# A seven-product second linear in a fused attention and 8-bit feed-forward kernel, with adding transfers and stores on ScalarE's queue

## The chip, the cores and the metric

The kernel runs on the 8 cores of one Trainium2 chip. Each core has its own engines (TensorE for matrix products, VectorE, ScalarE, GpSimd, which the profile calls POOL, and SyncE, which only issues transfers), its own SBUF and PSUM, and 16 DMA engines that the queues of SyncE, ScalarE and GpSimd share. Each core computes one of the 8 batch entries and the cores exchange nothing. The metric is the device time in microseconds of the slowest core.

## The reference

```python
# x: 8 x 4096 x 1024, R: 1024 x 1024, W1: 4096 x 1024, W2: 1024 x 4096
A = softmax(x R x^T + causal mask);  y = layernorm(x + A x)
def bitlinear(x, W, b):
    w_scale = clip(mean(abs(W)), 1e-5)
    Wq = clip(round(W / w_scale), -1, 1) * w_scale
    x_scale = clip(max(abs(x), rows), 1e-5)
    xq = clip(round(x * 127 / x_scale), -128, 127) * (x_scale / 127)
    return xq @ Wq.T + b
out = layernorm(y + bitlinear(gelu(bitlinear(y, W1, b1)), W2, b2))
```

Weights are -1, 0 or 1 times one scale per matrix, and activations are 8-bit integers times one scale per row, so both linears are products of small integers.

## The kernel before, in words

A core works on 32 tiles of 128 rows, in the order of `ORDER`: groups of four tiles, group 3 last. "Tile o" is the o-th in that order.

**Attention (tiles o = 0 to 31).** All of x is loaded to SBUF in bf16 (`enc_load`, 32 casting transfers on GpSimd's queue, at most 8 under way) and transposed on TensorE (L1044). For each group of four rows TensorE forms x R (L1078). For each tile it forms the scores in blocks of 512 columns (L1094), VectorE takes the maxima and copies the older blocks (L805, L808), ScalarE takes the exponentials (L694), TensorE transposes them (L1056) and multiplies by x into the two PSUM banks `pav` (L1119), and ScalarE divides by the row sum (L703, `rows_out`). The result is stored to HBM as `y1pre_h` by GpSimd's queue (L594), two SBUF buffers in turn. A tile needs 4 x (number of its last column block + 1) matmuls of 128x512, and 64 more where x R is formed.

**Weights, beside attention.** W1 and W2 come in 64 chunks of 128x1024 in f32 through four slots (`wslot`), loaded by SyncE's queue in one order (`weight_plan`). First ScalarE sums the absolute values of W1's 32 chunks (L644, phase one), then VectorE rounds W1 to -1, 0, 1 (L768, L770) while ScalarE sums W2 (phase two, 64 steps in turn), then VectorE rounds W2 (phase three). `w_due` spreads the steps over the tiles by their matmuls, and VectorE and ScalarE meet their steps at fixed places in each tile's program. A rounded chunk goes to one of three small buffers (`w8pairs`) and from there to HBM, so a slot is free once it is read.

**The feed-forward stage (tiles again, i = 0 to 31).** The queue of GpSimd loads y1pre and x of a tile (L577, L578); VectorE adds them (L847), ScalarE squares for the variance (L654), and VectorE normalises and rounds to 8 bits (`xprep_a`, `xprep_b`). TensorE transposes (L1151) and runs the first linear as eight groups of 8 matmuls (`mm1`, L1183), with four small matmuls for the bias per half (L1175). ScalarE takes the gelu (L740), VectorE the maximum of each 512 columns (L905), the scale and the 8-bit rounding (`quant_h`, L913), TensorE transposes the four quarters (L1151) behind the groups of the next tile, with the row scales behind the fourth (L1153), ScalarE copies them to bf16 (L672), and the second linear runs as two halves of 32 matmuls into `pav` (`mm2`, L1202), with two small matmuls for its bias (L1206). VectorE adds `pav` to y (L943), ScalarE squares (L752), GpSimd takes the inverse root (L620), VectorE normalises (L964), and GpSimd's queue stores (L626). TensorE's order is mm1 half, mm2 half of the tile before, and so on. Every engine runs its own program in order, held only by semaphores, so a wait holds everything behind it on that engine.

Of the kernel before, what the change touches and what calls it, by code (L numbers as in the profile page):

```python
# [8 lines left out]
F32 = mybir.dt.float32  # L9
# [3 lines left out]
I8 = mybir.dt.int8  # L13
# [16 lines left out]
NY = 6  # L30
# [71 lines left out]
def t_behind(i, sup):  # L102


    if i >= 1 and sup < 4:
        return [("h", i - 1, sup)]
    if sup == 5 and i + 1 < NT:
        return [("x", i + 1)]
    return []


class Chunk:

    def __init__(self, chunk, slot):
        self.chunk = chunk
        self.slot = slot
        self.readers = []
        self.nth = 0  # L120


def weight_plan():

    loads, steps = [], []
    count = {"sum": 0, "quant": 0}

    def load(chunk, slot):  # L130
        loads.append(Chunk(chunk, slot))
        return loads[-1]

    def step(kind, c):
        c.readers.append((kind, count[kind], len(steps)))
        steps.append((kind, count[kind], c))
        count[kind] += 1

    rows = []
    for n in range(32):  # L140
        rows.append(load(n, n % 4))
        step("sum", rows[-1])
    stay = {c.slot: c for c in rows[28:]}
    todo = list(range(28))
    sums = list(range(32, 64))
    k = 0
    for slot in range(4):
        step("quant", stay[slot])
        step("sum", load(sums.pop(0), slot))
    while todo:  # L150
        step("quant", load(todo.pop(0), k % 4))
        k += 1
        if len(sums) > 4:
            step("sum", load(sums.pop(0), k % 4))
            k += 1
    rows = []
    while sums:
        rows.append(load(sums.pop(0), k % 4))
        step("sum", rows[-1])
        k += 1  # L160
    for c in rows:
        step("quant", c)
    for n in range(32, 60):
        step("quant", load(n, k % 4))
        k += 1
    return loads, steps


W_LOADS, W_STEPS = weight_plan()
W_QCHUNK = [c.chunk for kind, _, c in W_STEPS if kind == "quant"]  # L170
W_PREV = []
_last = {}
for _c in W_LOADS:
    W_PREV.append(_last.get(_c.slot, [None])[-1])
    _last.setdefault(_c.slot, []).append(_c)
    _c.nth = len(_last[_c.slot])
W_MIXED = 32 + 64
W_PHASES = [(5, 13, 0, 32), (14, 22, 32, W_MIXED), (23, 27, W_MIXED, 128)]
SCALE_AT = (14, 23)
# [1099 lines left out]
```

## Time and profile before

| | |
|---|---|
| runs | 1706.11, 1707.26, 1845.78 us; median 1707.26 us |
| the profiled execution | span 1702.1 us on the slowest core (1693.2 to 1702.1 us over the cores); the page gives no other time for it, and the fastest run is 4.0 us longer than this span |
| busy | TensorE 1595.6 us (94%), VectorE 848.9 us, ScalarE 665.4 us, GpSimd 138.2 us |
| chain that ended last | TensorE 83%, DMA 8% |
| attention | to about 715 us, where ScalarE divides the last tile by its sum (L703) |
| feed-forward | from there to the end |

Busy time of TensorE is a sum of pipelined matmuls, so the table is read with the timeline: what counts is how far apart the starts of successive groups are, and where a row carries an idle time with the engine that ended it.

### The profile page before, as it was taken

The page shows a single profiled execution, that of the slowest core. Times are in us where ns is not written, and L with a number is a line of the kernel's source. Part 1 is how long each engine was busy: PE and PEld are TensorE (multiplying, and loading weights), DVE is VectorE, ACT ScalarE, POOL GpSimd, SP SyncE. Part 2 cuts the span into 40 slices and gives each one's busy share as a digit, 9 for nine tenths or more (in the row PEclk, how much of TensorE's full clock was granted, in tenths as well). Part 3 has the DMA queues.
Part 4 walks back from the last instruction along what each step waited for, and adds up shares of the span by engine and source line. Part 5 has one row for each costly group of instructions (what it writes and reads, how often), then busy time and mean ns, then how long its engine had stood idle before and what let it go on. Part 6 is the DMA issues. An engine that isn't in the chain of part 4 may idle for free.

```text
span 1702.1 us, 25447 instructions; the slowest of 8 cores (1693.2 to 1702.1 us)
## 1 busy us (share of the span) xinstructions
PE 1595.6 (94%) x8340; PEld 761.0 (45%) x8340; DVE 848.9 (50%) x1874; ACT 665.4 (39%) x1142; POOL 138.2 (8%) x238
## 2 busy tenths in 40 slices
PE   6599889999999996889999999999999999999995
PEld 3255444444445443334444444444444444444442
DVE  2233244554664632255655555565555556555542
ACT  1156543535423323334434343343434334343431
POOL 3100000000000000100100101010010101101000
PEclk9899989999999997899999999999999999999998
DMA  9955335665544418121111211111111111211000
GB/s 149 186 162 173 125 120 163 209 196 160 166 137 137 149 41 290 57 80 38 50 63 38 75 38 62 51 45 68 38 75 38 53 59 38 75 38 50 13 25 25
DMA packets 53778, 159.80 MB, mean 94 GB/s; under 512 B 6352, under 2 KB 14544, under 8 KB 53648
## 3 DMA queue, kind: packets, MB, share of 16 engines
q1 hardware_dynamic: 29232, 79.77, 15.2%
q0 software_dynamic: 24416, 78.39, 14.6%
q8 instruction: 70, 1.15, 0.3%
q14 instruction: 60, 0.49, 0.1%
HBM read 126.68 MB, written 41.94 MB: 99 GB/s over the span
## 4 chain that ended last, share of the span: by engine, by line
PE 83%; DMA 8%; issue 3%; ACT 3%; DVE 2%; POOL 1%; SPq 0%; DVEq 0%; ACTq 0%; POOLq 0%
PE bank L1183 26%; PE pav L1202 26%; PE bank L1094 10%; PE pav L1119 10%; PE bank L1078 5%; DMA big<-enc 3%; PE bank L1151 2%; DMA med<-enc 1%; DMA med<-w1t 1%; PE bank L1056 1%; ACT med L694 1%; PE bank L1175 1%; DMA y1pre_h<-med 1%; DMA med<-w2t 1%; PE pav L1206 1%
## 5 line engine op out<-in xcount | busy, mean ns | idle before, releaser
L1183 PE MATMUL bank<-big,med 128*128 128x512 fp8e4 x2048 | 478.8, 382 | 0.0
L1202 PE MATMUL pav<-big,med 128*128 128x512 fp8e4 x2048 | 452.3, 379 | 0.0
L740 ACT ACTIVATE big<-bank,stats 128x512 f32<-128x512 f32 x256 | 176.5, 691 | 550.0 <-PE bank L1183 550.0
L1202 PEld LDWEIGHTS pav<-big,med 128*128 128x128 bf16 x2048 | 199.0, 98 | 234.5
L1183 PEld LDWEIGHTS bank<-big,med 128*128 128x128 bf16 x2048 | 195.2, 98 | 223.8 <-issue 28.1
L905 DVE TENSOR_REDUCE stats<-big 128x1 f32<-128x512 f32 x256 | 175.2, 686 | 199.0 <-ACT big L740 198.2
L1094 PE MATMUL bank<-big,med 128*128 128x512 bf16 (+3 forms) x1152 | 254.4, 366 | 16.6 <-DVE med L805 14.2
L1119 PE MATMUL pav<-big,med 128*128 128x512 bf16 x1056 | 234.8, 381 | 19.1 <-ACT med L659 19.1
L672 ACT CAST med<-bank 128x1024 bf16<-128x1024 int8 x160 | 162.1, 1015 | 11.7 <-PE bank L1151 6.9
L1119 PEld LDWEIGHTS pav<-big,med 128*128 128x128 bf16 x1056 | 103.2, 98 | 140.4 <-issue 21.2
L1094 PEld LDWEIGHTS bank<-big,med 128*128 128x128 bf16 x1152 | 108.3, 99 | 120.6 <-issue 23.5
L805 DVE TENSOR_SCALAR_CACHE_REDUCE med<-bank 128x512 f32<-128x512 f32 x84 | 57.1, 689 | 115.7 <-PE bank L1094 112.6
L1078 PE MATMUL bank<-big,med 128*128 128x512 bf16 x448 | 100.8, 387 | 9.9 <-DVE big L790 9.9
L694 ACT ACTIVATE med<-bank,stats 128x512 bf16<-128x512 f32 (+3 forms) x60 | 35.7, 599 | 164.9 <-DVE stats L824 164.9
L913 DVE TENSOR_SCALAR big<-big,stats 128x1024 int8<-128x1024 f32 x128 | 95.6, 749 | 5.9 <-DVE stats L923 5.8
L659 ACT COPY med<-bank 128x1024 bf16<-128x1024 bf16 (+6 forms) x80 | 68.0, 862 | 58.2 <-PE bank L1056 57.9
L703 ACT ACTIVATE med<-pav,stats 128x1024 f32<-128x1024 f32 x32 | 35.4, 1105 | 133.8 <-PE pav L1119 99.4
L644 ACT ACTIVATE junk<-med 128x1024 fp8e4<-128x1024 f32 x64 | 67.5, 1054 | 51.6 <-DMA med<-w2t 38.9
L770 DVE SCALAR_TENSOR_TENSOR med<-med,stats 128x1024 fp8e4<-128x1024 f32 x64 | 82.2, 1285 | 6.7
L785 DVE CAST med<-bank 128x512 bf16<-128x512 f32 x59 | 40.6, 692 | 73.2 <-PE bank L1078 58.0
L1078 PEld LDWEIGHTS bank<-big,med 128*128 128x128 bf16 x448 | 44.2, 99 | 65.7 <-issue 15.4
L943 DVE SCALAR_TENSOR_TENSOR med<-pav,stats,med 128x1024 f32<-128x1024 f32 x32 | 41.1, 1284 | 61.0 <-PE pav L1206 61.0
(100 smaller groups left out, 1090.8 us busy)
## 6 DMA issues: line engine op xcount, KB each, us to landing
med<-w1t SPq DMA_DIRECT2D x60, 512.0 KB, 6.3
med<-w2t SPq DMA_DIRECT2D x60, 512.0 KB, 4.6
y1pre_h<-med POOLq DMA_DIRECT2D x32, 512.0 KB, 5.2
med<-y1pre_h POOLq DMA_DIRECT2D x32, 512.0 KB, 3.7
med<-enc POOLq DMA_DIRECT2D x32, 512.0 KB, 4.4
out<-med POOLq DMA_DIRECT2D x32, 512.0 KB, 3.0
big<-enc POOLq DMA_DIRECT2D x32, 256.0 KB, 16.5
w1q_h<-med SPq DMA_DIRECT2D x32, 128.0 KB, 4.2
```

Source lines behind the costliest of these rows:

```text
L644: q.activation(junk[:, :], wslot(c.slot), AF.Abs, saturate=False, accum_out=colab[j // 32][:, j % 32:j % 32 + 1]).then_inc(s_wabs, 1)
L659: q.copy(to, tbank(tb.slot[key])[:, 0:to.shape[1]]).then_inc(s_tc, 1)
L672: done = q.copy(to[:, 0:1024].rearrange("p (w r t) -> p w r t", w=2, r=4), b[:, 0:256].bitcast(I8).rearrange("p (w t r) -> p w r t", w=2, ...
L740: q.activation(hbig[:, 512 * sup:512 * (sup + 1)], bank[pf.slot[i, sup]][:, :], AF.Gelu, scale=s1c[:, i % 2:i % 2 + 1]).then_inc(s_g, 1)
L770: v.scalar_tensor_tensor(w8(j % 3), sl, wpt[w], w8(j % 3), ALU.is_gt, ALU.subtract, saturate=False).then_inc(s_wq, 1)
L905: v.reduce_max(habs[:, sup:sup + 1], hbig[:, 512 * sup:512 * (sup + 1)], axis=AXX, apply_absolute_value=True).then_inc(own.up(), 1)
L913: return v.tensor_scalar(hq8[:, 1024 * k:1024 * (k + 1)], hbig[:, 1024 * k:1024 * (k + 1)], ch, None, ALU.mult)
L1078: mm = t.matmul(ebank(m, e), Rsb(d)[:, 128 * e:128 * (e + 1)], efm(d, 512 * grp, 512 * (grp + 1)), start=(d == 0), stop=(d == 7))
L1094: mm = t.matmul(b[:, 0:w], encR(e)[:, 128 * (qi % 4):128 * (qi % 4 + 1)], efm(e, 512 * s, 512 * s + w), start=(e == 0), stop=(e == 7))
L1119: mm = t.matmul(pav[:, 512 * hf:512 * (hf + 1)], AT_sb(p)[:, 128 * n:128 * (n + 1)], etm(bb)[:, 512 * hf:512 * (hf + 1)], start=(last == 1 ...
L1183: mm = t.matmul(bank[pf.slot[i, sup]][:, :], xf[:, 128 * d:128 * (d + 1)], w1tb(d)[:, 512 * sup:512 * (sup + 1)], start=False, stop=(d == 7))
L1202: t.matmul(pav[:, 512 * hf:512 * (hf + 1)], hf_[:, 128 * c:128 * (c + 1)], w2tb(c)[:, 512 * hf:512 * (hf + 1)], start=(c == 0), stop=False)
```

## The change

- The second linear works on pairs of tiles. Each pair's 256 rows, 4096 hidden columns and 1024 output columns are cut in two each way, and seven products of 128x2048 by 2048x512 take the place of eight (the Winograd form of Strassen's scheme). The sums of activations S1 to S4 are made by VectorE in f16 (`fsums`), the sums of weights T1, T2, T3 and N4 by GpSimd in fp8 (`combine`), once, and stored to HBM beside the blocks; each product has 16 matmuls (`product`), and the results are put together by VectorE on the way from PSUM (`c11` to `c22_first`, `u2`, `u3`), by way of an f32 copy of the first product on ScalarE (`s1t`).
- The 32 pairs of small bias matmuls of the second linear, and the transposes of its row scales, go. The bias b2 is added to y by an adding transfer on GpSimd's queue (`b2_add`), and x is added to y1pre by another (`enc_add`), in place of VectorE's L847. Variances of the first normalisation come from VectorE's statistics instructions (`moments`) in place of ScalarE's square.
- Weights are rounded by a multiply to int8 and a limit to -1 and 1, into the chunk's own slot; the store is on GpSimd's queue, behind `combine` for W2, and a slot is free when its store has landed. The phases are at tiles 5 to 12, 13 to 20, 21 to 27 (before: 5 to 13, 14 to 22, 23 to 27).
- y1pre is stored from ScalarE's queue (`rows_store`), and loaded, and the output stored, from SyncE's. ScalarE's weight sums are spread between its copies. There are 8 y buffers in place of 6. R is loaded by casting transfers on GpSimd's queue, as before.

```diff
-    if i >= 1 and sup < 4:
-        return [("h", i - 1, sup)]
-    if sup == 5 and i + 1 < NT:
+    if i % 2:
+        if sup < 4:
+            return [("h", i - 1, sup)]
+    elif sup < 3:
+        return [("h", i - 1, sup + 1)] if i else []
+    if sup == 4 and i + 1 < NT:
         return [("x", i + 1)]
...
-W_PHASES = [(5, 13, 0, 32), (14, 22, 32, W_MIXED), (23, 27, W_MIXED, 128)]
+W_PHASES = [(5, 12, 0, 32), (13, 20, 32, W_MIXED), (21, 27, W_MIXED, 128)]
...
             for c, p in zip(W_LOADS, W_PREV):
                 if p is not None:
-                    kind, j, at_step = p.readers[-1]
-                    w_stores(W_QUANTS[at_step])
+                    kind, n = p.free
                     if kind == "sum":
-                        q.wait_ge(s_wabs, j + 1)
+                        q.wait_ge(s_wabs, n)
+                    elif kind == "hi":
+                        q.wait_ge(s_whi, n)
+                    else:
+                        q.wait_ge(s_wst[p.slot], 16 * n)
                 q.dma_start(wslot(c.slot), w_src(c.chunk)).then_inc(s_wld[c.slot], 16)
...
+            def combine(c):
+                def blk(name):
+                    n = 7 if name == "B12" else BLOCKS[name]
+                    return whole(c)[:, 256 * n:256 * (n + 1)].bitcast(F8)
+                for to, x, y in (("T1", "B12", "B11"), ("T3", "B22", "B12"), ("T2", "B22", "T1"),
+                                 ("N4", "B21", "T2")):
+                    if to in ("T2", "N4"):
+                        q.wait_ge(own.sem, own.n)
+                    q.tensor_tensor(blk(to), blk(x), blk(y), ALU.subtract, saturate=False).then_inc(own.up(), 1)
+                q.wait_ge(own.sem, own.n)
+            def w_store(j):
+                c = W_STORES[j]
+                q.wait_ge(s_wq, j + 1)
+                if c.chunk < 32:
+                    r, n = divmod(c.chunk, 4)
+                    q.dma_start(w1q_h[128 * r:128 * (r + 1), 512 * n:512 * (n + 1)],
+                                whole(c)[:, 0:512]).then_inc(s_wst[c.slot], 16)
+                else:
+                    combine(c)
+                    n = c.chunk - 32
+                    q.dma_start(w2q_h[:, 128 * n:128 * (n + 1), :].rearrange("b p c -> p b c"),
+                                whole(c)[:, 0:1792].rearrange("p (b c) -> p b c", b=7)).then_inc(
+                                    s_wst[c.slot], 16)
+            def enc_add(k):
+                q.wait_ge(s_y1ld[k % NY], 16 * (k // NY + 1))
+                q.dma_start(y1t(k % NY), enc[128 * ORDER[k]:128 * (ORDER[k] + 1), :],
+                            accum_op=ALU.add).then_inc(s_xin[k % NY], 16)
+            def b2_add(k):
+                q.wait_ge(s_xq, k + 1)
+                q.dma_start(y1t(k % NY), b2r_i[:, :], accum_op=ALU.add).then_inc(s_b2[k % NY], 16)
...
+            def rows_store(o):
+                j = o % 2
+                q.wait_ge(s_avfree, o + 1)
+                q.dma_start(y1pre_h[128 * ORDER[o]:128 * (ORDER[o] + 1), :], ost(j)).then_inc(s_ost[j], 16)
...
+            def fsums(p):
+                for name, x, op, y in (("S1", "A21", ALU.add, "A22"), ("S3", "A11", ALU.subtract, "A21"),
+                                       ("S2", "S1", ALU.subtract, "A11"), ("S4", "A12", ALU.subtract, "S2")):
+                    if name == "S1":
+                        v.wait_ge(s_tc, tc.index["h", 2 * p + 1, 3] + 1)
+                    if name == "S2":
+                        v.wait_ge(s_fsum, 4 * p + 1)
+                    if name == "S4":
+                        v.wait_ge(s_fsum, 4 * p + 3)
+                    v.tensor_tensor(fm(name), fm(x), fm(y), op).then_inc(s_fsum, 1)
...
+            for s in range(NP + 2):
+                a, b, p, done = 2 * s, 2 * s + 1, s - 1, 2 * s - 4
+                if s >= 2:
+                    mean_second(done)
+                    mean_second(done + 1)
+                if s < NP:
+                    xprep_b(b)
+                if s >= 2:
+                    var_second(done)
+                    var_second(done + 1)
+                if 1 <= s <= NP:
+                    fsums(p)
+                if s >= 2:
+                    final(done)
+                    final(done + 1)
+                if s < NP:
+                    red(a, 0)
+                    if a + 2 < NT:
+                        moments(a + 2)
+                if 1 <= s <= NP:
+                    c21_first(p)
+                if s < NP:
+                    red(a, 1)
+                    red(a, 2)
+                    quant_h(a)
+                if 1 <= s <= NP:
+                    c11(p)
...
-            for i in range(1, NT + 1):
-                for half in range(2):
-                    if i < NT:
-                        mm1(i, half)
...
+            for s in range(NP + 1):
+                a, b, p = 2 * s, 2 * s + 1, s - 1
+                if s:
+                    h_transp(a - 1, 0)
+                if s < NP:
+                    mm1(a, 0)
+                else:
+                    for sup in range(3):
+                        transp_behind(a, sup)
+                if s == 0:
+                    for n in range(len(pairs_of(NT - 1))):
+                        a_transp(NT - 1, n)
+                    av(NT - 1)
+                if s:
+                    product(p, "P1")
+                if s < NP:
+                    mm1(a, 1)
+                if s:
+                    product(p, "P2")
+                    product(p, "P6")
+                if s < NP:
+                    mm1(b, 0)
+                if s:
+                    product(p, "P5")
+                    product(p, "P7")
+                if s < NP:
+                    mm1(b, 1)
+                if s:
+                    product(p, "P3")
+                    product(p, "P4")
```

On TensorE, in the feed-forward stage: L1183 and L1343 are matmuls of the first linear (bank0 to bank3), L1202 and L1384 of the second (`pav`), L1175 and L1335 the bias of the first, L1206 that of the second, L1151 and L1310 transposes. Before, the second half of a tile's first linear and what follows it:

```order
L1183 MATMUL bank0<-big,med 128x512 x8
L1183 MATMUL bank1<-big,med 128x512 x8
L1151 MATMUL bank4<-med 128x128 x2
L1153 MATMUL bank4<-ident,med 128x128
L1183 MATMUL bank2<-big,med 128x512 x8
L1183 MATMUL bank3<-big,med 128x512 x8
L1202 MATMUL pav<-big,med 128x512 x32
L1206 MATMUL pav<-med 128x512 x2
```

The same place in the change, in the first tile of a pair:

```order
L1343 MATMUL bank0<-big,med 128x512 x8
L1310 MATMUL bank5<-med 128x128 x2
L1312 MATMUL bank5<-ident,med 128x128
L1343 MATMUL bank1<-big,med 128x512 x8
L1343 MATMUL bank2<-big,med 128x512 x8
L1343 MATMUL bank3<-big,med 128x512 x8
L1384 MATMUL pav<-big 128x512 x16
L1384 MATMUL pav<-big,med 128x512 x16
```

Two products of 16 (P2 and P6) stand where a half of 32 stood, and the bias rows are gone; over the four halves of a pair there are 16, 32, 32 and 32 matmuls where there were four times 32.

On VectorE, in the same stage, before: L857 and L859 finish a tile's variance, L962 and L964 normalise the output tile, L905 are maxima after the gelu, L919 to L923 the scale and L913 the 8-bit rounding that the transposes wait for.

```order
L857 SCALAR_TENSOR_TENSOR stats<-stats 128x1
L859 TENSOR_SCALAR stats<-stats 128x1
L962 TENSOR_TENSOR stats<-stats 128x1
L964 TENSOR_SCALAR med<-med,stats 128x1024
L905 TENSOR_REDUCE stats<-big 128x1 x4
L919 TENSOR_REDUCE stats<-stats 128x1
L921 TENSOR_SCALAR stats<-stats 128x1
L923 RECIPROCAL stats<-stats 128x1
L913 TENSOR_SCALAR big<-big,stats 128x1024
```

In the change: L1091 and L1094 finish an output tile's variance, L1035 are the sums S1, S3, S2, S4, L1101 and L1103 normalise, L1002 are the maxima (2048 columns, then 1024 twice), L955 to L962 the statistics of a coming tile.

```order
L1091 SCALAR_TENSOR_TENSOR stats<-stats 128x1
L1094 TENSOR_SCALAR stats<-stats 128x1
L1035 TENSOR_TENSOR med<-med 128x2048
L1035 TENSOR_TENSOR big<-big,med 128x2048
L1035 TENSOR_TENSOR med<-med,big 128x2048
L1035 TENSOR_TENSOR med<-big,med 128x2048
L1101 TENSOR_TENSOR stats<-stats 128x1
L1103 TENSOR_SCALAR med<-med,stats 128x1024
L1101 TENSOR_TENSOR stats<-stats 128x1
L1103 TENSOR_SCALAR med<-med,stats 128x1024
L1002 TENSOR_REDUCE stats<-med 128x1
L955 BN_STATS stats<-big 128x6
```

Four sums of 2048 columns, two normalisations and the statistics now stand between the variance and the last maxima of the pair's first tile; the rounding (L1010) comes ten rows further on.

On SyncE, in phase two, before: L553 loads a chunk, L539 stores a rounded one, and in brackets is what the row waits for (s_wabs: ScalarE's sum of the slot's last chunk; s_wq: VectorE's rounding).

```order
L553 DMA med<-w1t 128x1024
L553 DMA med<-w2t 128x1024 [waits s_wabs]
L539 DMA w1q_h<-med 128x512 [waits s_wq]
L553 DMA med<-w1t 128x1024
L553 DMA med<-w2t 128x1024 [waits s_wabs]
```

In the change (s_wst0 and s_wst2: the store out of slot 0 or 2 has landed):

```order
L574 DMA med<-w2t 128x1024 [waits s_wabs]
L574 DMA med<-w1t 128x1024 [waits s_wst2]
L574 DMA med<-w2t 128x1024 [waits s_wabs]
L574 DMA med<-w1t 128x1024 [waits s_wst0]
L574 DMA med<-w2t 128x1024 [waits s_wabs]
```

The stores have gone from this queue to GpSimd's, and a load of W1 waits for the landed store of the chunk that was in its slot, two rounded chunks earlier.

## Rows read from the trace of the kernel before

**Rows 1.** The page's first part: busy us (share of span) xinstructions of TensorE.

```profile
PE 1595.6 (94%) x8340; PEld 761.0 (45%) x8340; DVE 848.9 (50%) x1874; ACT 665.4 (39%) x1142; POOL 138.2 (8%) x238
```

**Rows 2.** Busy time by stretch: stretch, length, busy us (xinstructions) per engine, granted clock, DMA.

```profile
1000.00:1061.60 61.60, 61.60 (x310) 28.71 (x309) 35.03 (x84) 25.79 (x41) 6.79 (x12) 1.00 0.14 52
```

**Rows 3.** Timeline of TensorE, one feed-forward tile: start us, us, engine line op xcount.

```profile
1009.34 0.39 PE L1206 MATMUL pav<-med 4*128 4x512 bf16 x2
1009.36 0.59 PE L1175 MATMUL bank<-med 4*128 4x512 bf16 x4
1009.88 1.90 PE L1183 MATMUL bank<-big,med 128*128 128x512 fp8e4 x8
...
1017.45 0.38 PE L1151 MATMUL bank<-med,big 128*128 128x128 f32 x2
1017.67 0.22 PE L1153 MATMUL bank<-ident,big 128*128 128x128 bf16 x1
1017.73 7.07 PE L1202 MATMUL pav<-big,med 128*128 128x512 fp8e4 x32
1024.73 0.40 PE L1175 MATMUL bank<-med 4*128 4x512 bf16 x4
1025.06 3.63 PE L1183 MATMUL bank<-big,med 128*128 128x512 fp8e4 x16
```

**Rows 4.** Timeline of TensorE in attention: in brackets the idle time before and its releaser.

```profile
82.04 3.57 PE L1119 MATMUL pav<-big,med 128*128 128x512 bf16 x8 [17.85 <-ACT med L659]
...
88.86 2.32 PE L1119 MATMUL pav<-big,med 128*128 128x512 bf16 x10
...
663.24 3.57 PE L1094 MATMUL bank<-big,med 128*128 128x512 bf16 x8 [14.18 <-DVE med L805]
...
667.25 2.87 PE L1094 MATMUL bank<-big,med 128*128 128x512 bf16 x8
```

**Rows 5.** Timelines of GpSimd, ScalarE and VectorE: what lies behind those two waits.

```profile
68.25 1.06 POOL L594 DMA_DIRECT2D y1pre_h<-med  x2
...
80.31 1.11 ACT L703 ACTIVATE med<-pav,stats 128x1024 f32<-128x1024 f32 x1 [33.55 <-DMA y1pre_h<-med]
...
654.28 0.69 DVE L863 CAST med<-med 128x1024 bf16<-128x1024 f32 x1 [30.16 <-DMA med<-b2r_i]
```

**Rows 6.** DMA issues: out<-in, queue, xcount, KB each, median us from issue to landing.

```profile
med<-w1t SPq DMA_DIRECT2D x60, 512.0 KB, 6.3
...
med<-y1pre_h POOLq DMA_DIRECT2D x32, 512.0 KB, 3.7
med<-enc POOLq DMA_DIRECT2D x32, 512.0 KB, 4.4
out<-med POOLq DMA_DIRECT2D x32, 512.0 KB, 3.0
big<-enc POOLq DMA_DIRECT2D x32, 256.0 KB, 16.5
w1q_h<-med SPq DMA_DIRECT2D x32, 128.0 KB, 4.2
```

**Rows 7.** Groups by line: out<-in xcount, busy us, mean ns of one, idle before it.

```profile
L672 ACT CAST med<-bank 128x1024 bf16<-128x1024 int8 x160 | 162.1, 1015 | 11.7 <-PE bank L1151 6.9 <-PE bank L1153 4.8
...
L768 DVE TENSOR_SCALAR med<-med,stats 128x1024 fp8e4<-128x1024 f32 x64 | 48.1, 751 | 45.2 <-DMA med<-w1t 44.2 <-DVE stats L808 0.4
...
L847 DVE SCALAR_TENSOR_TENSOR med<-med 128x1024 f32<-128x1024 f32 x32 | 39.2, 1226 | 12.0 <-DMA med<-enc 8.7
L879 DVE TENSOR_REDUCE stats<-med 128x1 f32<-128x1024 f32 x32 | 39.0, 1220 | 3.3
...
L790 DVE COPY big<-bank 128x1024 bf16<-128x1024 bf16 x32 | 21.8, 687 | 15.1 <-PE bank L1044 14.8
```

**Rows 8.** Groups by line, GpSimd's two inverse roots, as in rows 7.

```profile
L582 POOL TENSOR_TENSOR stats<-stats 128x1 f32<-128x1 f32 x32 | 28.2, 881 | 259.4 <-DVE stats L859 259.4
...
L620 POOL TENSOR_TENSOR stats<-stats 128x1 f32<-128x1 f32 x32 | 17.9, 558 | 507.0 <-DVE stats L955 507.0
```

More of the change, by code:

```diff
@@ L118, in __init__ @@
         self.slot = slot
-        self.readers = []
         self.nth = 0
+        self.free = None
 def weight_plan():
[L127 to L139, printed above, removed]
+    loads, steps, stores = [], [], []
+    on_slot = [0] * 4
@@ new lines, in weight_plan, with load, store, sum_of @@
+    stored = [0] * 4
+    count = {"sum": 0, "q1": 0, "pair": 0}
+    nxt = [0]
+    def load(chunk, slot=None):
+        if slot is None:
+            slot = nxt[0] % 4
+            nxt[0] += 1
+        c = Chunk(chunk, slot)
+        on_slot[slot] += 1
+        c.nth = on_slot[slot]
+        loads.append(c)
+        return c
+    def store(c):
+        stored[c.slot] += 1
+        stores.append(c)
+        c.free = ("st", stored[c.slot])
+    def sum_of(c):
+        steps.append(("sum", count["sum"], c, None))
+        count["sum"] += 1
+        c.free = ("sum", count["sum"])
@@ L140, in weight_plan, with quant, pair @@
+    def quant(c):
+        steps.append(("q1", len(stores), c, None))
+        store(c)
+    def pair(lo, hi):
+        steps.append(("qa", len(stores), lo, hi))
+        steps.append(("qb", len(stores), lo, hi))
+        count["pair"] += 1
+        hi.free = ("hi", count["pair"])
+        store(lo)
+    kept = []
     for n in range(32):
-        rows.append(load(n, n % 4))
-        step("sum", rows[-1])
-    stay = {c.slot: c for c in rows[28:]}
+        kept.append(load(n))
+        sum_of(kept[-1])
@@ L156, in weight_plan @@
-    rows = []
+            sum_of(load(sums.pop(0)))
+    kept = []
     while sums:
[L158 to L170, printed above, removed]
+        kept.append(load(sums.pop(0)))
+        sum_of(kept[-1])
@@ L171 @@
+    pair(kept[0], kept[1])
+    pair(kept[2], kept[3])
+    for n in range(14):
+        lo = load(32 + n)
+        pair(lo, load(48 + n))
+    return loads, steps, stores, stored
+W_LOADS, W_STEPS, W_STORES, W_STORED = weight_plan()
 W_PREV = []
-_last = {}
+_on = {}
 for _c in W_LOADS:
-    W_PREV.append(_last.get(_c.slot, [None])[-1])
-    _last.setdefault(_c.slot, []).append(_c)
-    _c.nth = len(_last[_c.slot])
+    W_PREV.append(_on.get(_c.slot))
+    _on[_c.slot] = _c
 W_MIXED = 32 + 64
-W_PHASES = [(5, 13, 0, 32), (14, 22, 32, W_MIXED), (23, 27, W_MIXED, 128)]
@@ L179 @@
[L179 to L180 removed]
+W_PHASES = [(5, 12, 0, 32), (13, 20, 32, W_MIXED), (21, 27, W_MIXED, 128)]
+SCALE_AT = (13, 21)
 def w_due(o):
@@ L1213, in tensor_prog @@
+                if p == 0:
+                    t.wait_ge(s_w2[BLOCKS[b]], 32)
+                for c in range(16):
+                    mm = t.matmul(pav[:, 512 * half:512 * (half + 1)], fm(a)[:, 128 * c:128 * (c + 1)],
+                                  w2b(b, c), start=(first and c == 0), stop=(c == 15),
+                                  skip_group_check=not first)
+                mm.then_inc(s_pr, 1)
             t.wait_ge(s_idf, 1)
```

744 lines of the change are left out of this document (391 added, 353 removed), and 3 rows, old and new, of the table mm.

## The prediction

> **What bounds the kernel now.** I read the page first: TensorE is busy 94% of the span [rows 1]. Then one stretch of the feed-forward stage, two tiles long: TensorE is busy all of its 61.6 us at full granted clock, VectorE 35.0 and ScalarE 25.8 [rows 2]. So there an instruction taken from TensorE is worth its whole length, until another engine's order is late for it. Then TensorE's timeline, start to start [rows 3]: 32 matmuls of the second linear take 7.00 us (0.219 each), and the bias matmuls of both linears 0.54 where those of the first alone take 0.33. Last, the waits in attention: TensorE stands twice for long, 17.9 us before 82 us and 14.2 us before 663 us, and runs its next matmuls at half pace (8 in 3.57 us, where 0.219 each gives 1.75) [rows 4]. Behind the first stands ScalarE, which waits 33.6 us for a landed y1pre store; GpSimd could issue that store only at 68.3 us, after its 32 loads of x. Behind the second stands VectorE, idle 30.2 us for a bias load that GpSimd issues late [rows 5].
>
> The sum is made against the profiled span, 1702.1 us. The runs are 4.0 (fastest) and 5.2 us (median 1707.26) longer, so I add 5.
>
> **TensorE's saving.** 2048 matmuls of the second linear become 16 x 112 = 1792: 256 x 0.219 = 56.1 us. 32 bias pairs go: 32 x (0.54 - 0.33) = 6.7. 32 transposes of scales go, 0.06 each [rows 3]: 1.9. Together **64.7 us**, if nothing takes its place.
>
> **Does VectorE keep up?** A pair's step on TensorE is 16 groups of 1.75, 7 products of 3.50, 4 bias groups of 0.33, 8 transposes of 0.22 and 2 of 0.28: 55.8 us. I wrote the step down from its start, where the first transpose of the last pair's second tile goes out. The hard point is the first transpose of tile a's hidden rows, behind the first group of mm1(b, 0): by the same pieces TensorE wants it at 28.2 us. VectorE's way there:
> - ScalarE copies the third quarter behind its transpose at 6.4 us (1.0 each [rows 7]) and then squares two finished tiles, with a gelu between: done at about 10.6. VectorE stands until then, since the variance is ahead of the sums in its order.
> - Variance 0.6, then S1 to S4, two normalisations 2.1, maximum over 2048 columns 2.3, statistics 2.0, one onto-y step 0.75, two maxima 2.4, scale and first quarter rounded 1.7. Reductions go by 1.22 per 1024 columns, the others by 0.75 [rows 7].
>
> The sums are the unknown. No row has two 16-bit tensors. From below, a 16-bit copy takes 0.687 for 1024 columns, two columns a cycle; that makes 1.22 for 2048. From above, two f32 tensors take 1.226 for 1024 [rows 7]; that makes 2.3. I take 1.22, because the width of the operands is what the 16-bit row shares with the sums. Then the rounding is ready at 27.2, **1.0 us before TensorE wants it**; with 2.3 it is ready at 31.5, 3.3 late in each of 15 steps. The Trainium skill (VectorE: DVE Perf Modes, The perf-mode tier table) has two-tensor operations on 16-bit data at two per cycle, 1224 ns for 2048; by it the sum is as I take it, and no run here shows it yet.
>
> All other waits of TensorE in the step have 3 us or more: P5 to P4 each find their bank read out one group earlier, and tile b's rounding ends 3 us before the next step. I allow **3 us** over the stage for the thin margin.
>
> The loads of y have a longer way: output store, y1pre load, adding transfer, all before GpSimd's root for the next tile. Store 3.0 and load 3.7 [rows 6] bring them to 25.5 us, the root to 27.5; VectorE needs it at 30. The b2 addition is issued at about 12.5 (behind two roots) and must have landed at 22.4, where VectorE uses that y. An addition is bounded from below by the plain load of x, 4.4, and from above by the longest crowded load, 16.5 [rows 6]; since it reads what it adds to as well as its source, I take twice the plain one, 8.8, the row it is nearest to in kind. That is hidden by 1.1 us (2.1 with the margin above); uncovered, each us costs 15.
>
> **The end.** The last pair's products have no first linear between them: P2 waits for ScalarE's copy, P5 for VectorE's c11, 1.25 us each. I count **3 us** lost; what follows the last product is as long as before (add, square, root, normalise, store).
>
> **Attention, first wait.** The store now goes out on ScalarE's queue two tiles ahead of its wait; a tile takes 6.8 us there (82.0 to 88.9 [rows 4]). If it lands as the loads of x beside it do, in 16.5 [rows 6], 16.5 - 13.6 = 3 us remain; if sooner, nothing. Gain 17.9 + 1.8 (slow matmuls) - 3 = **16.7 us**.
>
> **Attention, second wait.** The bias load leaves SyncE's queue ahead of the weight loads. VectorE reaches the place at 654.3 - 30.2 = 624; TensorE stood from 649 [rows 4, 5]. New in front are the last weight store, a y1pre load, an x addition and the statistics: 8 + 3.7 + 8.8 + 2 = 22.5, so VectorE is back at 647. Gain 14.2 + 1.8 + 1.1 (the second slow group) less 2 for what I overlook: **15 us**.
>
> **Weights, phase two.** A slot now waits for its store. W1's rounded chunks use two slots in turn; one turn is a load of 6.3, rounding 1.6, a store of 4.2 [rows 6, 7] and 1.0 of issues: 13.1 us for two chunks. The plan allows, in tiles 13 to 20, 816 matmuls x 0.219 / 64 steps x 4 = 11.2. Twelve steady turns lose 23 us at most; nothing, if loads and stores are quicker with fewer in the queue. Already now VectorE stands 44.2 us here for W1's loads [rows 7] while TensorE goes on, because a tile's products with x cover the wait. So I take **6 us** lost. Phase three: 940 matmuls in tiles 21 to 27 allow 25.7 us per two pairs of chunks; load 6.7, roundings 3.3, the way to the next place 3.5, four subtractions 5 and store 6.9 make 25.4. Nothing lost, nothing to spare.
>
> Start of the feed-forward stage: the waits of before come back in another form (statistics of tile 2 need the adding transfer); counted at nothing. ScalarE's sums between copies and the earlier x transposes hide behind scores; if not, they stand in the range.
>
> **Sum.** 1702.1 - 64.7 + 3 + 3 - 16.7 - 15 + 6 = 1617.7; with 5, **1623 us**, 4.9% below the median.
>
> **Rivals.**
> - *VectorE's order is late.* The f16 sums go at one column a cycle, or the statistics are slower than a maximum. For: a margin of 1.0 us on some 20 instructions. Against: two columns a cycle in the 16-bit row. Time: 3.3 x 15 + 4.3 at the end = 54 more, 1677.
> - *The adding transfers are late.* GpSimd's addition of b2 holds VectorE at c21_first, and behind it the rounding that TensorE waits for. It costs nothing up to 10.9 us from issue to landing (the 22.4 - 12.5 and the margin), then 15 for each us. At 16.5, the row's upper bound: 84 more, 1707; from there on slower than before, and at 20 it is 1760. For: four additions per step go through the one queue where there was none. Against: the engines' share was 14% there [rows 2].
> - *The weights hold attention.* Phase two loses its 23 us, and phase three is over by 2.7 us in each of 8 turns, because subtractions and roundings hold each other up. Time: 17 + 22 = 39 more, 1662. Two rows point at the mechanism: the same root on GpSimd takes 0.88 us at one place and 0.56 at another [rows 8], beside different VectorE work. The Trainium skill (SBUF — State Buffer, two separate sides) has GpSimd and a VectorE operation that uses two ports, as the rounding does, exclude each other for a whole instruction; by that rule this rival is the likelier of the three, and the difference of the two rows agrees with it.
> - *More is gained:* the small waits of attention go too, 1595.
>
> **Chances.** Forecast 0.53 (its own range 1602 to 1648), weights 0.19, VectorE 0.14, transfers 0.10, more 0.04. The range leaves out the transfers and the ends: 1597 to 1690. This kernel's runs can tell about 2% from no change. Faster by over 2% (below 1673): forecast, weights, more, 0.76. Within 2%: VectorE and a third of the transfers, 0.17. Slower: 0.07.
>
> **What would show it.** The step: second linear of 112 matmuls per pair, starts of P1 to P1 55.8 us apart, no idle time before the transposes of hidden rows. The sums: near 1.22 us each. The b2 addition: under 10 us to landing. No wait of TensorE over 5 us near 64 to 82 and after the last x R; SyncE's waits on landed stores in phase two without idle TensorE. I am wrong if TensorE waits in each step: behind VectorE's rounding it is the first rival, with VectorE in turn idle for a transfer the second; and if attention ends later than 715 - 25 it is the third.

## The result, and the profile after

The changed kernel takes **1648.74 us** (median of 4 runs) beside 1707.04 for the one before: a ratio of 0.9656, 95% interval 0.964 to 0.9672. The prediction was 1623, range 1597 to 1690. The sign and the range held. One term of the sum failed by far: 6 us for phase two of the weights, where 53.5 were lost. Some runs here are disturbed and several per cent longer; all ratios leave them out.

The profile after, of the slowest core: the page's busy times, its chain of waits, and three groups by line (columns as in rows 7).

```profile
span 1647.1 us, 24787 instructions; the slowest of 8 cores (1632.7 to 1647.1 us)
...
PE 1541.8 (94%) x7988; PEld 736.5 (45%) x7988; DVE 922.7 (56%) x1787; ACT 641.1 (39%) x1062; POOL 242.5 (15%) x284
...
PE 80%; DMA 11%; DVE 3%; issue 3%; ACT 2%; DVEq 0%; POOL 0%; ACTq 0%; POOLq 0%; SPq 0%
...
L712 ACT ACTIVATE junk<-med 128x1024 fp8e4<-128x1024 f32 x64 | 67.6, 1056 | 170.4 <-DMA med<-w2t 155.3
...
L865 DVE TENSOR_SCALAR med<-med,stats 128x1024 int8<-128x1024 f32 x64 | 58.5, 913 | 88.3 <-DMA med<-w1t 72.9
...
L638 POOL TENSOR_TENSOR med<-med 128x512 fp8e4<-128x512 fp8e4 x64 | 72.8, 1145 | 123.9 <-DVE med L868 119.3
```

TensorE is busy 53.8 us less than in [rows 1] and for the same share of the span, so its idle time did not grow overall. But ScalarE's weight sums (L712) stood 155.3 us for W2's chunks, 38.9 before.

Where the time went is read from one mark per tile: the start of ScalarE's division (L703 before, L762 after), in us. The other columns are experiments, below.

| tile | before | after | own buffers | own buffers, nine tiles | slot wait alone | store moved alone |
|---|---|---|---|---|---|---|
| 1 | 42.68 | 40.13 | 40.92 | 42.67 | 41.72 | 44.39 |
| 2 | 80.31 | 58.95 | 59.74 | 61.50 | 78.60 | 63.21 |
| 11 | 195.42 | 173.75 | 173.72 | 173.18 | 192.47 | 179.84 |
| 19 | 401.61 | 433.43 | 389.91 | 373.13 | 439.64 | 389.63 |
| 22 | 491.29 | 521.45 | 477.92 | 463.26 | 544.00 | 479.00 |
| 27 | 636.83 | 666.98 | 623.46 | 608.79 | 689.54 | 624.54 |
| 28 | 668.76 | 679.43 | 635.91 | 621.24 | 721.11 | 636.98 |
| 31 | 714.52 | 727.60 | 684.07 | 669.40 | 764.03 | 685.01 |

By the first two columns the change gains 18.8 us between tiles 1 and 2 and 19.5 between 27 and 28, the two long waits. It **loses 53.5 between tiles 11 and 19**, phase two, where both kernels run the same number of matmuls to within four. From tile 31's division to the end before takes 987.6 us and after 919.5, a gain of 68.1.

**Phase two, read.** ScalarE's timeline, in tiles 13 and 14 (in brackets the idle time before and its releaser):

```profile
205.78 1.06 ACT L712 ACTIVATE junk<-med 128x1024 fp8e4<-128x1024 f32 x1 [11.10 <-DMA med<-w2t]
206.74 0.19 ACT L712 ACTIVATION_READ_ACCUMULATOR junk<-med 128x1 f32 x1
206.84 0.67 ACT L753 ACTIVATE med<-bank,stats 128x512 bf16<-128x512 f32 x1
...
221.57 1.06 ACT L712 ACTIVATE junk<-med 128x1024 fp8e4<-128x1024 f32 x1 [9.72 <-DMA med<-w2t]
222.53 0.19 ACT L712 ACTIVATION_READ_ACCUMULATOR junk<-med 128x1 f32 x1
222.62 0.99 ACT L717 COPY med<-bank 128x1024 bf16<-128x1024 bf16 x1
```

TensorE's, the same stretch:

```profile
207.74 0.73 PE L1215 MATMUL bank<-ident,med 128*128 128x128 bf16 x6 [4.17 <-ACT med L753]
208.32 3.28 PE L1253 MATMUL bank<-big,med 128*128 128x512 bf16 x8
...
212.17 1.89 PE L1253 MATMUL bank<-big,med 128*128 128x512 bf16 x8
...
223.76 1.01 PE L1203 MATMUL bank<-ident,big 128*128 128x128 bf16 x8 [7.75 <-ACT med L717]
```

And the waits of SyncE's queue from 170 to 425 us (line <- releaser: us in total, times, longest):

```profile
SPq L573 <- DMA w1q_h<-med: 224.7, 30, 23.4
```

Read from the bottom: SyncE stands 224.7 of these 255 us for a landed store of a rounded W1 chunk. The next W2 chunk stands behind that wait on the queue. ScalarE stands for the chunk, and its exponentials or its copy of transposes come late. TensorE waits for these, and its next eight matmuls take 3.28 us where the same eight show 1.89 a little later. There are fifteen such waits from 174 to 420 us, 54 us together, the longest 10.2; all but the first are named for ScalarE. They are not the whole account, because the kernel before waits here too. Between the marks of tiles 11 and 19 TensorE is idle for 51.9 us and was idle for 14.5 before: 37.4 of the 53.5. The other 16.1 are busy time: the same matmuls take longer, at a mean granted clock of 0.89 in place of 0.97.

How the turn broke shows in SyncE's own rows, the issues of W1's loads. In the quiet stretch, from 283.42 to 367.01, thirteen intervals are 6.4 us each on average, so a turn of two chunks takes 12.9, about my 13.1. Around a tile that forms x R the queue stands, from 252.77 and again from 367.01:

```profile
252.77 0.33 SPq L574 DMA_DIRECT2D med<-w1t  x1
...
272.29 0.33 SPq L574 DMA_DIRECT2D med<-w1t  x1
...
283.42 0.33 SPq L574 DMA_DIRECT2D med<-w1t  x1
...
367.01 0.33 SPq L574 DMA_DIRECT2D med<-w1t  x1
...
386.93 0.33 SPq L574 DMA_DIRECT2D med<-w1t  x1
```

VectorE rounds only at fixed places, and in those tiles the roundings left over come after the copies of x R. So 19.5 us pass from one load to the next, and 19.9 at the next such tile. Both of W1's slots are full meanwhile (VectorE rounds the two chunks one behind the other, at 268.1 and 269.9), so nothing can be loaded ahead.

**The feed-forward step, read.** VectorE's sums of activations and the rounding that I had called the tightest place, then TensorE's transpose of it:

```profile
1062.61 1.22 DVE L1035 TENSOR_TENSOR med<-med 128x2048 f16<-128x2048 f16 x1
...
1066.21 1.22 DVE L1035 TENSOR_TENSOR med<-big,med 128x2048 f16<-128x2048 f16 x1
...
1077.64 0.75 DVE L1010 TENSOR_SCALAR med<-med,stats 128x1024 int8<-128x1024 f32 x1 [0.18 <-DVE stats L1018]
```

```profile
1051.23 0.38 PE L1310 MATMUL bank<-med 128*128 128x128 f32 x2
...
1079.58 0.38 PE L1310 MATMUL bank<-med 128*128 128x128 f32 x2
...
1107.06 0.38 PE L1310 MATMUL bank<-med 128*128 128x128 f32 x2
```

The step is 55.83 us, with no idle TensorE. The sums take 1.22 us each. The first quarter is rounded 27.16 us after the step's start and wanted at 28.35: 1.2 us to spare.

### The profile page after: what moved, and what is told of

The parts are those of the page before. It is cut to its first block, busy times and chain, and to the rows that moved or that the text cites. A ratio compares the mean times of both kernels' runs of the same rounds, so it can differ in the third digit from the quotient of the medians.

```text
span 1647.1 us, 24787 instructions; the slowest of 8 cores (1632.7 to 1647.1 us)
## 1 busy us (share of the span) xinstructions
PE 1541.8 (94%) x7988; PEld 736.5 (45%) x7988; DVE 922.7 (56%) x1787; ACT 641.1 (39%) x1062; POOL 242.5 (15%) x284
## 4 chain that ended last, share of the span: by engine, by line
PE 80%; DMA 11%; DVE 3%; issue 3%; ACT 2%; DVEq 0%; POOL 0%; ACTq 0%; POOLq 0%; SPq 0%
PE bank L1343 27%; PE pav L1384 23%; PE pav L1277 10%; PE bank L1253 10%; PE bank L1237 5%; DMA med<-w1t 5%; DMA w1q_h<-med 4%; PE bank L1310 2%; DMA med<-w2t 2%; PE bank L1335 1%; PE bank L1215 1%; PE bank L1225 1%; DVE med L865 1%; DVE med L868 1%; PE bank L1203 1%
## 5 line engine op out<-in xcount | busy, mean ns | idle before, releaser
L1343 PE MATMUL bank<-big,med 128*128 128x512 fp8e4 x1024 | 240.5, 384 | 0.0
L1343 PE MATMUL bank<-big 128*128 128x512 fp8e4 x1024 | 238.1, 381 | 0.0
L1384 PE MATMUL pav<-big,med 128*128 128x512 fp8e4 x1024 | 228.8, 379 | 1.1 <-DVE big L1040 0.9
L775 ACT ACTIVATE big<-bank,stats 128x512 f32<-128x512 f32 x128 | 87.9, 687 | 301.9 <-PE bank L1343 217.6
L1384 PE MATMUL pav<-big 128*128 128x512 fp8e4 x768 | 173.6, 379 | 0.9 <-ACT med L846 0.9
L1277 PEld LDWEIGHTS pav<-big,med 128*128 128x128 bf16 x1056 | 103.8, 99 | 124.8 <-issue 6.8
L1253 PEld LDWEIGHTS bank<-big,med 128*128 128x128 bf16 x1152 | 109.8, 101 | 108.7 <-issue 12.1
L1384 PEld LDWEIGHTS pav<-big,med 128*128 128x128 f16 x1024 | 99.8, 98 | 119.2 <-issue 2.0
L1343 PEld LDWEIGHTS bank<-big,med 128*128 128x128 bf16 x1024 | 97.7, 99 | 109.9 <-issue 12.1
L1343 PEld LDWEIGHTS bank<-big 128*128 128x128 bf16 x1024 | 97.1, 98 | 107.5 <-issue 8.9
L712 ACT ACTIVATE junk<-med 128x1024 fp8e4<-128x1024 f32 x64 | 67.6, 1056 | 170.4 <-DMA med<-w2t 155.3
L775 ACT ACTIVATE med<-bank,stats 128x512 f32<-128x512 f32 x128 | 87.9, 687 | 95.1 <-PE bank L1343 95.1
L1384 PEld LDWEIGHTS pav<-big 128*128 128x128 f16 x768 | 74.9, 98 | 91.7 <-issue 1.3
L1237 PE MATMUL bank<-big,med 128*128 128x512 bf16 x448 | 102.7, 391 | 11.5 <-ACT med L753 10.4
L1002 DVE TENSOR_REDUCE stats<-big 128x1 f32<-128x1024 f32 (+1 forms) x48 | 75.5, 1575 | 49.9 <-ACT big L775 49.8
```

The costliest lines, as they stand in the source:

```text
L712: q.activation(junk[:, :], wslot(c.slot), AF.Abs, saturate=False, accum_out=colab[j // 32][:, j % 32:j % 32 + 1]).then_inc(s_wabs, 1)
L775: q.activation(hbig(i)[:, 512 * sup:512 * (sup + 1)], bank[pf.slot[i, sup]][:, :], AF.Gelu, scale=s1c[:, i % 2:i % 2 + 1]).then_inc(s_g, 1)
L1002: v.reduce_max(habs[:, part:part + 1], hbig(i)[:, 512 * lo:512 * hi], axis=AXX, apply_absolute_value=True).then_inc(own.up(), 1)
L1237: mm = t.matmul(ebank(m, e), Rsb(d)[:, 128 * e:128 * (e + 1)], efm(d, 512 * grp, 512 * (grp + 1)), start=(d == 0), stop=(d == 7))
L1253: mm = t.matmul(b[:, 0:w], encR(e)[:, 128 * (qi % 4):128 * (qi % 4 + 1)], efm(e, 512 * s, 512 * s + w), start=(e == 0), stop=(e == 7))
L1277: mm = t.matmul(pav[:, 512 * hf:512 * (hf + 1)], AT_sb(p)[:, 128 * n:128 * (n + 1)], etm(bb)[:, 512 * hf:512 * (hf + 1)], start=(last == 1 ...
```

## The experiments

**1. Own buffers.** W1's rounded chunks go to two small buffers of their own, so a slot is free once it is read.

```diff
         steps.append(("q1", len(stores), c, None))
-        store(c)
+        stores.append(c)
+        c.free = ("wq", len(stores))
...
-                    limited(0, w8(c)).then_inc(s_wq, 1)
+                    if j >= 2:
+                        v.wait_ge(s_w8[j % 2], 16 * (j // 2))
+                    limited(0, w8(j)).then_inc(s_wq, 1)
```

> The change, with W1's rounded chunks written to two small buffers of their own, so that a slot is free once VectorE has read it (as before the change) and not when the store has landed. From tile 12's division on ScalarE to tile 20's, the changed kernel lost 55 us against the one before. Theory A (the slot's wait for its store holds SyncE's queue, and with it the W2 chunks that ScalarE sums): nearly all of the wait goes, 35 to 50 us less, 1600 to 1614 us. Theory B (the sums' new place between ScalarE's copies is the fault, whatever the loads do): SyncE no longer waits for landed stores, but ScalarE's copies still stand behind sums; at most 15 us less, 1634 to 1649. Theory C (eight tiles in place of nine don't cover the loads): 0 to 10 us less.

Measured: 1606.33 us, ratio 0.9402 (0.9385 to 0.9418), 42.4 less than the change. Between tiles 11 and 19 it loses 10.0 us against before, in place of 53.5 (the expectation counts these tiles from one, as 12 and 20). SyncE waits for no landed W1 store there, above all for VectorE's rounding of the slot (160 to 420 us):

```profile
SPq L577 <- DVE med L876: 176.6, 32, 20.8
```

The landed store is now VectorE's wait, two chunks back: 10.1 us in nine waits, the longest 2.2. Theory A holds for 43.5 of the 53.5. What is left stands mostly at the start of phase two: three waits of TensorE for ScalarE up to 215 us, 11.9 together. There ScalarE stands for the first W2 chunks, whose loads still wait for a rounding each. Experiment 8 takes this rest away.

**2. The sums behind the exponentials**, their place before the change (slots still wait for stores):

```diff
                         if p == 0 and o >= 2:
                             rows_store(o - 2)
-                        one_sum()
```

> The change, with ScalarE's weight sums put back behind the exponentials of their tile, their place before the change; slots still wait for landed stores. Theory A: the loads come no sooner, a late sum now holds the next tile's copies instead of this one's; within 10 us of the change, 1638 to 1658. Theory B: TensorE's waits for ScalarE's copies go, 30 to 50 us less, 1600 to 1620. Theory C: no change.

Measured: 1636.88 us, ratio 0.9576 (0.9555 to 0.9597), 11.9 less. That is a little beyond the 10 of A and far from B's 30: the place of the sums has a part, a small one.

**3. Both together.**

> Own buffers for W1's rounded chunks and the sums behind the exponentials. If A alone holds, this equals the own buffers alone within 8 us. If A and B both have a part, it is 10 us or more below the better of the two alone. If C is the cause, still 1640 or more.

Measured: 1614.21 us, ratio 0.9446 (0.9432 to 0.946). It is 7.9 us worse than the own buffers alone. Once the chunks come in time, the place between the copies is the better one. So I do not call the place a cause: as I read it, it decides where a late chunk is paid for. Why behind the exponentials is worse then was not followed further.

**4. Phase two one tile longer**, from the other end.

```diff
-W_PHASES = [(5, 12, 0, 32), (13, 20, 32, W_MIXED), (21, 27, W_MIXED, 128)]
+W_PHASES = [(5, 11, 0, 32), (12, 20, 32, W_MIXED), (21, 27, W_MIXED, 128)]
...
```

> The change with phase two in tiles 12 to 20 (phase one in 5 to 11), so that 64 steps have nine tiles as before the change, and 892 matmuls in place of 816. Theory C: the loss of phase two shrinks by 30 us or more, 1600 to 1620, unless phase one becomes short. Theory A: the turn of two chunks (a load, a rounding, a store, in one queue) has 12.2 us in place of 11.2 and still needs more; 5 to 15 us less, 1634 to 1644. Theory B: within 8 us of the change.

Measured: 1625.6 us, ratio 0.9506 (0.9482 to 0.9531), 23.1 less. That is more than I gave A, less than C asked for: eight tiles in place of nine add to the loss, and the own buffers alone bring nearly twice as much.

**5. The slot wait alone, in the kernel before.**

```diff
                     if kind == "sum":
                         q.wait_ge(s_wabs, j + 1)
+                    else:
+                        q.wait_ge(s_wst[j % 3], 16 * (j // 3 + 1))
```

> The kernel before, with one cost of the change put in by itself: SyncE loads into a slot that held a chunk for rounding only when that chunk's store has landed; buffers, places of the sums and phases as before. If the wait for a landed store is what cost phase two its 55 us, this loses 25 to 60 us against before, 1732 to 1767 us, with ScalarE's sums idle for W2 chunks far longer than 39 us. If it needs the sums between the copies or the eight tiles too, under 12 us.

Measured: 1754.69 us, ratio 1.0276 (1.019 to 1.0362): slower by 48.1 us; the whole interval lies above 1, if not above 1.02. Between tiles 11 and 22 it loses 55.7 us against before, about what the change lost, without any of its other parts. The row I had named for it was the wrong one: ScalarE's idle time for W2 chunks rose only from 38.9 to 53.6 us. Here the late chunks are met by VectorE, as the waits from 180 to 560 us show:

```profile
DVE med L770 <- DMA med<-w1t: 117.4, 20, 14.6
...
ACT med L696 <- DVE stats L826: 130.0, 12, 19.5
```

Before, these two waits were 44.2 and 76.2 us over the same tiles (190 to 500 us). So the wait for the store by itself is enough to lose what the change lost, and the order of the programs decides which engine shows it.

**6. The store moved alone.** The kernel before with y1pre stored from ScalarE's queue, behind the first copy two tiles on, and no stores in GpSimd's loop.

```diff
-                q.wait_ge(s_avfree, o + 1)
-                q.dma_start(y1pre_h[128 * qi:128 * (qi + 1), :], ost(j)).then_inc(s_ost[j], 16)
...
+                        if p == 0 and o >= 2:
+                            rows_store(o - 2)
...
```

> The kernel before, with one part of the change: y1pre is stored from ScalarE's queue, behind the first copy of the next tile but one, in place of GpSimd's queue. GpSimd's queue then stands for no division and issues the bias load as soon as the last x R has let go of its place. My reading of the two long waits of attention (a store behind 32 loads of x, a bias load behind stores): both go, 18 to 21 us at 64 to 82 us and 14 to 19 us at the last x R, so 32 to 40 us less than before, 1667 to 1676 us. Rival (the first wait is the crowded transfers themselves, not the queue's order): the store lands no sooner, at most 5 us there. Rival (the second wait is a weight transfer's): at most 5 us there.

Measured: 1673.26 us, ratio 0.9779 (0.9693 to 0.9866), 33.3 less than before. Both long waits are gone from TensorE's timeline: tiles 1 to 2 and 27 to 28 take 18.8 and 12.4 us, as in the change. The bias load was not moved by hand: it left early because GpSimd's queue no longer stood for a division.

**7. One more reduction** of 2048 columns ahead of the scale of tile a's hidden rows.

```diff
                     red(a, 2)
+                    v.reduce_max(habs[:, 0:1], hbig(a)[:, 0:2048], axis=AXX,
+                                 apply_absolute_value=True).then_inc(own.up(), 1)
                     quant_h(a)
```

> The change, with one more VectorE maximum over 2048 columns (2.28 us) in each pair's step, ahead of the scale of tile a's hidden rows. In the changed kernel's trace the first quarter was rounded 1.2 us before TensorE reached its transpose. If that place is the tightest of the step, each of 15 steps becomes 1.1 us longer and the whole 16 us, 1660 to 1668 us, with a TensorE wait for the rounding in every step. If VectorE has a tighter place elsewhere, 30 us or more; if the work can be caught up, under 5 us.

Measured: 1667.57 us, ratio 0.9756 (0.9685 to 0.9827), 18.8 more than the change. TensorE, two steps:

```profile
1090.13 0.41 PE L1312 MATMUL bank<-med 128*128 128x128 f32 x2 [1.10 <-DVE med L1010]
...
1147.25 0.41 PE L1312 MATMUL bank<-med 128*128 128x128 f32 x2 [1.10 <-DVE med L1010]
```

2.28 us of work brings a wait of 1.10, so 1.18 were to spare, and the step is 57.12 us long, 1.29 more than 55.83. Such a wait stands in thirteen steps, at the place that the order had pointed to, and in these steps TensorE waits nowhere else. The first step pays too: its wait at this place grew from 10.0 to 13.7 us.

**8. Own buffers, phase two in tiles 13 to 21**, phase three in 22 to 27.

> The change with own buffers for W1's rounded chunks, and phase two in tiles 13 to 21, phase three in 22 to 27. With own buffers phase two still lost 10 us against the kernel before, in TensorE's waits for ScalarE's copies. If what is left there is short cover, nine tiles give 5 to 10 us back; phase three has 852 matmuls in place of 940 for its eight turns, 23.3 us a turn, and by my count of 25.4 it loses up to 17. Sum 1600 to 1615 us; below 1600 if phase three has more room than I counted.

Measured: 1589.46 and 1591.47 us, ratio 0.9303 (0.9194 to 0.9412), some 16 us below experiment 1 and below what 25.4 us for a turn of phase three would allow. From tile 22 to 28 it takes 157.98 us, experiment 1 157.99: phase three lost nothing with six tiles. The gain is in phase two: from tile 11 to 19 it takes 199.95 us, 16.2 less than experiment 1 and 6.2 less than before, with TensorE idle for 8.5 us.

**9. Own buffers, phase two in tiles 13 to 22**, phase three in 23 to 27.

> Own buffers, with phase two in tiles 13 to 22 and phase three in 23 to 27. Phase three has 764 matmuls here, 20.9 us for a turn of two pairs of chunks. By the 25.4 us that I had counted for a turn it loses 36 us and phase two gives back 5 at most: some 1620 us. By the turns of about 22 us that the trace shows in phase three with own buffers and nine tiles, it loses 9: some 1595.

Measured: 1606.29 us, ratio 0.941 (0.9394 to 0.9425), 16 more than experiment 8. From tile 22's division (465.40) to tile 28's (639.31) it takes 173.9 us against 158.0. Here phase three is short. GpSimd's subtractions for the sixteen pairs of chunks, eight turns, run from 435.5 to 610 us: 21.8 for a turn, and 20.3 in the stretch from 474.7 to 566.0. So my 25.4 was too high by some 4. The loss lies between the two that I gave; why it is 16 and not 9 the runs do not tell.

**10. The first step.** Experiment 8, with the statistics of tile 2 behind the rounding of tile 0's hidden rows in the first pair's step.

```diff
-                    if a + 2 < NT:
+                    if 0 < a < NT - 2:
                         moments(a + 2)
...
+                if s == 0:
+                    moments(2)
                 if a + 2 < NT:
                     xprep_a(a + 2)
```

> Own buffers, phase two in tiles 13 to 21, and one edit more: in the first pair's step the statistics of tile 2 stand behind the rounding of tile 0's hidden rows instead of ahead of it. With own buffers and nine tiles VectorE stood 21.6 us there for the adding transfer of tile 2's x, and TensorE 10.9 us for the rounding behind it, with its next eight matmuls at half pace. Expected 9 to 13 us less than that kernel's 1590, 1577 to 1582 us. Rival: tile 2's statistics come late for the next step instead, and TensorE's wait of 4.6 us grows by as much; then no gain.

Measured: 1587.06 us, ratio 0.9296 (0.9282 to 0.931), the lowest median of the study. TensorE's wait in experiment 8, then what stands in its place:

```profile
691.12 0.66 PE L1323 MATMUL bank<-med 128*128 128x128 f32 x2 [10.88 <-DVE med L1023]
```

```profile
684.04 0.41 PE L1325 MATMUL bank<-med 128*128 128x128 f32 x2 [0.86 <-DVE med L1023]
...
695.47 0.41 PE L1325 MATMUL bank<-med 128*128 128x128 f32 x2 [2.25 <-DVE med L1010]
```

The 10.9 us became 0.9 and 2.3, and the other wait did not grow (4.7). From the first bias matmul of the feed-forward stage to the end it takes 931.4 us against 938.7, 7.3 less; attention was 2.9 longer in the profiled run of this kernel. The profiled spans differ by 4.4 us and the medians by 3.4, so the forecast of 9 to 13 was too high. The intervals of experiments 8 and 10 overlap, so the whole time does not show the gain; the timeline of the step does.

**11. The output from SyncE's queue**, in the kernel before.

> The kernel before, with its output stored from SyncE's queue in place of GpSimd's. In the trace of before the last store's packets are over at 1693 us and the span ends at 1702; with the change the span ends within 1 us of the last landing. If it is the end of GpSimd's program after its own transfers, this kernel's span ends within 1 us of the last landing and the time falls by 8 to 10 us, 1697 to 1700. If it is something else at the end of a program, no change beyond 3 us.

Measured: 1703.26 us, ratio 0.9987 (0.9975 to 0.9999). The last packets are over some 5.5 us before the end of the span; before it was 9, after the change 0.6. So moving the output off GpSimd's queue takes some 3.5 us from this end, and my expectation of 8 to 10 falls. In time it is 3.4 us by the medians and 2.2 by the ratio, whose interval only just leaves out 1. What fills the rest stays open.

## Why the prediction was right, and where it was wrong

- **TensorE's saving** (64.7): ten tiles before are 299.07 us apart, two are 59.81; the step after is 55.83. 16 x 3.98 = 63.7. Right. Two small slips: the stretch of 61.6 us in [rows 2] is longer than the two tiles it was called, and the pieces listed for the new step add up to 56.1, not 55.8.
- **VectorE's margin** (+3, 1.0 us to spare): 1.2 to spare, nothing lost; experiment 7 measures it. The sums were at the lower bound I took. The Trainium skill (VectorE: DVE Perf Modes, The perf-mode tier table) has 1224 ns for two 16-bit operands of 2048 columns; the trace agrees, with 1218 to 1226 ns over 64 of them.
- **The adding transfers** (8.8 assumed, bounds 4.4 and 16.5): b2 lands in 5.6 us, x in 5.9 (medians), and b2 never later than 9.1. I was too careful; the 10.9 us from which the second rival would have cost time did not occur. In the regular steps TensorE never waits for them; in the first step it does (experiment 10).
- **The end** (+3): the last pair's waits are 1.03, 0.51, 0.88 and 0.94 us, 3.4 together. "As long as before" after the last product was wrong, to the good: 17.6 us before, 8.3 after. The stretch past the last landing makes some 8.5 of these 9.3, and experiment 11 accounts for some 3.5 of that. This is luck, since nothing in the sum foresaw it, and it is most of the 9.4 us by which the feed-forward stage beat the forecast (68.1 against 64.7 less 3 and 3).
- **The start of the feed-forward stage** (nothing): four waits of TensorE add up to 13.5 us before and 16.5 after. They came back in another form, 3.1 longer.
- **The first long wait** (-16.7): -18.8. The stores there landed in 8.4 to 11.5 us among the loads of x, so the 3 us that I left standing went too. **The second** (-15): -19.5, of which 2.4 went again by tile 31. Experiment 6 shows that both were the queue's order: both went with the stores alone.
- **Phase three** (nothing): nothing lost between tiles 19 and 27. My reason was wrong: a turn takes 21.8 us in experiment 9 and not 25.4, so there were some 4 to spare in 25.7.
- **Weights, phase two** (+6, bounds 0 and 23): **+53.5. This step failed.** The turn itself was right (12.9 against 13.1). The upper bound counted twelve steady turns and left out what stands between them: the way to VectorE's next fixed place, which I had put into phase three's turn and not into this one, the two tiles with x R (19.5 us between loads), and the first four sums, each behind a store. And "a tile's products with x cover the wait" does not hold where ScalarE waits ahead of the copies that these products need. Nor had it held in full before: TensorE was idle for 14.5 us in these tiles. Experiments 1 and 5 show it from both sides: without the wait 42 us come back, and the wait alone costs 48.
- **The rival "weights hold attention"** had the right place and the wrong half: it put 22 of its 39 us into phase three. The exclusion it named is seen, but small. VectorE's timeline in phase three, then GpSimd's:

```profile
530.30 2.52 DVE L865 TENSOR_SCALAR med<-med,stats 128x1024 int8<-128x1024 f32 x2
...
541.01 0.75 DVE L865 TENSOR_SCALAR med<-med,stats 128x1024 int8<-128x1024 f32 x1 [4.03 <-DMA med<-w2t]
```

```profile
527.40 4.87 POOL L638 TENSOR_TENSOR med<-med 128x512 fp8e4<-128x512 fp8e4 x4 [7.13 <-DVE med L868]
...
535.43 4.61 POOL L638 TENSOR_TENSOR med<-med 128x512 fp8e4<-128x512 fp8e4 x4 [1.44 <-DVE med L868]
```

Two roundings that overlap with subtractions take 2.52 us, one alone 0.75; four subtractions take 4.87 beside them and 4.61 alone. The overlapping pair is 1.0 us longer than two alone, about one subtraction (1.15 us in the mean). By the rule of the Trainium skill (SBUF — State Buffer, two separate sides) one waits for the other's whole instruction; the trace agrees with that. Between tiles 19 and 27 nothing was lost by it.

The errors of the sum, in us of span: phase two was 47.5 too low, the start of the feed-forward stage 3.1 and TensorE's saving 1.0. Against that, the end of the program came out 8.9 better than counted, the two long waits 4.2, the margin 3, attention's first two tiles 2.5 (runs differ there by as much) and phase three 1.7. The balance is 31.3 us too low, where the span was missed by 29.4; 1.9 are not accounted for.

So the number was partly luck: some 20 us of gains that were not foreseen hid part of the 47.5. The time is just outside the forecast's own range (1602 to 1648), and by the prediction's own sign, attention ending later than 690 us, it is the third rival that came true: attention ended at 727.6. The whole range held the result because it reached to that rival.

## What to carry to other kernels

A buffer that is freed by a landed store instead of by its reader adds the store to every turn, on top of the reader's wait for its place. Everything behind it on an in-order queue pays, also loads for another engine. When you bound such a turn, count the places where its steps stand in each engine's program, and the tiles in which none comes; the steady turn is the lower bound, not the middle. Before you call a wait covered, look for what stands behind the waiting instruction on its own engine.

## What was not expected of the hardware

- An adding transfer of 512 KB from HBM onto SBUF took 5.4 to 6.0 us to landing on GpSimd's queue, in the medians of its four groups, against 4.4 for the plain load of x in [rows 6]: a quarter to a third longer, not twice. Single ones took longer, up to 12.4 us at the start of the feed-forward stage. The two kernels' other transfers differ, so the addition is not the only difference.
- The span ended 9 us after the last landing where GpSimd's queue carried the output, some 5.5 where SyncE's did, and 0.6 in the changed kernel. Only the first step of that is tested (experiment 11).
